# Attention plus ternary feed-forward on one core: the weight stage in another order

## Chip, cores and metric

One Trainium2 chip, one of its cores. The metric is the device time of one execution in microseconds, as the median of several runs. TensorE does the matmuls and transposes (PE in the profile; its weight loads are PEld), VectorE is DVE, ScalarE is ACT, GpSimd is POOL, and SyncE (SP) issues the transfers from HBM.

## What is computed

For 8 x 1024 tokens of 512 numbers: a layer norm, then attention with 16 heads and a feed-forward layer whose weights are made ternary, both added to the input. The weights' part of the reference is this:

```python
def ternarize_weights(w):
    gamma = jnp.mean(jnp.abs(w))
    return jnp.sign(jnp.round(w / (gamma + EPS))) * gamma
...
h = bitlinear(x, w_fc)
h = jax.nn.gelu(h, approximate=False)
return bitlinear(h, w_proj)
...
x = x + _L0_attn_ref(xn, W_qkv, W_o) + _L0_ffn_ref(xn, w_fc, w_proj)
```

So a ternary weight is +1 above a threshold, -1 below its negative and 0 between; the threshold is half of the mean absolute value of the whole matrix. `w_fc` (2048 x 512) is called the up weight here, `w_proj` (512 x 2048) the down weight, `W_o` (512 x 512) the output weight.

## The kernel before

Three stages follow one another, each in a block of its own with a barrier of all engines between: `weight_stage`, which prepares the weights once and takes about the first 74 us; `token_stage`, a loop over 16 tiles of 512 tokens with the projections and the feed-forward layer; and `attention_output_stage`. Each engine runs its own list of instructions in the order in which the code issues them, and semaphores tie the lists together. The change touches `weight_stage` alone.

The weight stage transposes the qkv weight on TensorE and splits it into a high and a low half-precision part (ScalarE makes the high part, VectorE the low part). Meanwhile SP has issued the loads of the first tile of x, and of the up weight in four pieces of 1 MB; then it waits for the qkv transposes (the output weight takes over their buffer) and issues the output weight and the down weight in four pieces (lines 136 to 146).

From there on, the steps that this document speaks of:

- *Up threshold.* ScalarE takes the absolute values of each of the four up pieces with a running sum per partition (`fc_sum`, line 363). TensorE adds the 128 partial sums by a matmul with ones (`add_parts(0)`, line 324), and VectorE makes the threshold of it (`thresholds(0)`, lines 209 to 212).
- *x of the first tile.* VectorE normalises it (line 255), TensorE transposes it (line 304), ScalarE copies the high part (line 384) and VectorE subtracts to get the low part (line 266).
- *Up masks and blocks.* VectorE compares each of the four pieces with the threshold, above (line 215) and below (line 216). TensorE turns 16 blocks: `difference`, eight matmuls with the identity and its negative (lines 311 and 312), into one of three PSUM buffers; ScalarE copies each block out (`fc_out`, line 375). A block waits until the copy three before it has freed its buffer.
- *Down threshold.* ScalarE's four Abs sums of the down pieces (`proj_sum`, line 370), TensorE's `add_parts(1)`, VectorE's `thresholds(1)`.
- *Output weight.* VectorE takes its maximum per partition (line 260), Pool the maximum over partitions (line 166), VectorE a scale of it (lines 270 to 272). TensorE transposes it in 16 matmuls (line 339), ScalarE makes the high part (line 400) and VectorE the low part (line 278).
- *Down masks and blocks.* As for the up weight, in four pieces (lines 221 and 222) and 16 blocks, copied by ScalarE (line 403); after each block TensorE adds a column sum of the block two before it (`column_sum`, line 317). The end of the stage is VectorE's copy of the column sums (line 286).

The order on TensorE is: x transposes, `add_parts(0)`, 16 up blocks, output weight, `add_parts(1)`, 16 down blocks. The waits that hold the order together around the change are few:

```python
def proj_sum(k):
    act.wait_ge(ld_proj[k], 16)
    if k:
        act.wait_ge(parts, 4 + k)
...
def add_parts(k):
    pe.wait_ge(parts, 4 * k + 4)
...
def proj_piece(k):
    dve.wait_ge(full16, 4 * (k + 1))
```

`full16` counts finished blocks and `out16` copied ones, `tern` finished pairs of masks, `parts` finished Abs sums, `reduced` Pool's maxima.

## Time and profile before

| | us |
|---|---|
| median of 3 runs | 3299.98 (3299.77 to 3300.56) |
| the profiled execution | 3298.3 |
| its span, first to last instruction | 3296.5 |
| TensorE busy in the span | 3230.9 (98%) |
| VectorE busy | 2433.6 (74%) |
| ScalarE busy | 1992.1 (60%) |
| Pool busy | 1828.3 (55%) |
| first matmul of the token stage | at 74.41 |
| mean granted TensorE clock | 0.985 of full |

Times in a timeline are counted from the first instruction of the span. A row has the start, the duration, the engine, the line of the kernel, the operation with what it writes and reads, and how often it follows itself; in brackets stands how long the engine had been idle before, and what released it. The granted clock is given as a share of full: 1.00 is 2.4 GHz and 0.50 is 1.2 GHz.

### The profile page before, as it was taken

What the parts mean: (1) busy time and instruction counts of PE and PEld (TensorE: products, weight loads), DVE (VectorE), ACT (ScalarE), POOL (GpSimd) and SP (SyncE); (2) the same over time, 40 slices, a digit from 0 to 9 for tenths busy, and PEclk for the clock granted to TensorE, in tenths of its full rate; (3) what the DMA queues carried; (4) which work ended last, traced back from release to release, by engine and by line L of the source; (5) the groups of instructions that cost most, each with busy time, mean ns of one, the idle gap of its engine ahead of it and who ended that gap; (6) DMA issues with size and microseconds to landing.
All of it is one profiled execution on the core that took longest, in us unless ns stands there. A gap on an engine that the chain in (4) does not pass through costs nothing.

```text
span 3296.5 us, 73574 instructions
## 1 busy us (share of the span) xinstructions
PE 3230.9 (98%) x30468; PEld 1552.7 (47%) x30468; DVE 2433.6 (74%) x3472; ACT 1992.1 (60%) x2969; POOL 1828.3 (55%) x659
## 2 busy tenths in 40 slices
PE   5999999999999999998999999999999999999899
PEld 4444444444444444442444444444444444544344
DVE  6777666666666777667888888888888888888544
ACT  6444443444444444440888888888888888888711
POOL 0333322323233333320888988988988998898800
PEclk8999999999999999996999999999999999999999
DMA  4132222222222223224443443344343343332296
GB/s 179 77 84 102 77 90 82 85 92 75 97 70 100 61 103 83 103 56 86 76 77 74 87 79 78 77 86 78 71 90 76 73 85 80 75 82 61 75 340 233
DMA packets 376191, 309.36 MB, mean 94 GB/s; under 512 B 300800, under 2 KB 317184, under 8 KB 365568
## 3 DMA queue, kind: packets, MB, share of 16 engines
q1 hardware_dynamic: 375872, 304.69, 34.5%
q8 instruction: 251, 4.11, 0.5%
q14 instruction: 68, 0.56, 0.1%
HBM read 96.99 MB, written 139.46 MB: 72 GB/s over the span
## 4 chain that ended last, share of the span: by engine, by line
PE 49%; issue 1%; DVE 1%; POOL 1%; DMA 1%; ACT 1%; SPq 0%; POOLq 0%; ACTq 0%; DVEq 0%
PE es_for_maxima_and_scores L1204 27%; PE outputs L1225 13%; PE misc L1259 6%; PE es_for_maxima_and_scores L1300 3%; DVE half_maxima L1135 1%; POOL probs_sum L1051 1%; ACT probs L1083 0%; DMA k_stackT<-attention_scratch 0%; PE misc L1242 0%; DMA q_stackT<-stack_scratch 0%; POOL out_normed L1058 0%; DVE q_stackT L1158 0%; ACT k_stackT L1094 0%; ACT k_stackT L1089 0%; DMA q_stackT<-maxima_rows 0%
## 5 line engine op out<-in xcount | busy, mean ns | idle before, releaser
L1135 DVE TENSOR_REDUCE half_maxima<-es_for_maxima_and_scores 128x1 f32<-128x512 f32 x2048 | 1275.8, 683 | 249.0 <-PE es_for_maxima_and_scores L1204 233.3
L1083 ACT ACTIVATE probs<-es_for_maxima_and_scores,scalars 128x512 f32<-128x512 f32 x2048 | 1248.2, 696 | 316.2 <-PE es_for_maxima_and_scores L1204 312.7
L1051 POOL TENSOR_TENSOR probs_sum<-probs_sum,probs 128x2048 f32<-128x2048 f32 x224 | 1026.3, 4582 | 23.8 <-POOL probs_sum L1051 0.4
L1204 PE MATMUL es_for_maxima_and_scores<-k_stackT,q_stackT 96*32 96x512 f16 x8192 | 852.9, 389 | 11.9 <-DMA q_stackT<-stack_scratch 11.1
L1204 PE MATMUL es_for_maxima_and_scores<-q_stackT,k_stackT 98*32 98x512 f16 x8192 | 841.7, 384 | 9.3 <-issue 6.9
L1225 PE MATMUL outputs<-probs,v_rows 128*32 128x512 f32 x4096 | 539.2, 594 | 2.2 <-ACT probs L1083 0.8
L525 POOL TENSOR_TENSOR gelu_sum<-gelu_sum,gelu_out 128x1024 f32<-128x1024 f32 x96 | 254.6, 2652 | 451.8 <-ACT gelu_out L696 451.8
L1204 PEld LDWEIGHTS es_for_maxima_and_scores<-q_stackT,k_stackT 98*32 98x32 f16 x8192 | 327.4, 137 | 348.7 <-ACT probs L1083 108.2
L1051 POOL TENSOR_TENSOR probs_sum<-probs 128x2048 f32<-128x2048 f32 x64 | 293.2, 4581 | 225.8 <-ACT probs L1083 225.8
L1204 PEld LDWEIGHTS es_for_maxima_and_scores<-k_stackT,q_stackT 96*32 96x32 f16 x8192 | 245.7, 96 | 313.1 <-DVE half_maxima L1135 174.8
L758 PE MATMUL psA<-tile_xh,ternary_fcT 128*128 128x512 f16 x1024 | 388.1, 379 | 1.1 <-PEq L87 1.1
L758 PE MATMUL psA<-tile_xl,ternary_fcT 128*128 128x512 f16 x1024 | 388.1, 379 | 0.0
L770 PE MATMUL psC<-ternary_projT,h_lo 128*128 128x512 f16 x1024 | 388.1, 379 | 0.0
L770 PE MATMUL psC<-ternary_projT,h_hi 128*128 128x512 f16 x1024 | 388.0, 379 | 0.0
L696 ACT ACTIVATE gelu_out<-psA,scalars 128x1024 f32<-128x1024 f32 x128 | 142.5, 1114 | 344.5 <-PE psA L758 344.5
L525 POOL TENSOR_TENSOR gelu_sum<-gelu_out 128x1024 f32<-128x1024 f32 x16 | 41.0, 2566 | 514.0 <-ACT gelu_out L696 514.0
L593 DVE TENSOR_SCALAR h_hi<-gelu_out,scalars 128x1024 f16<-128x1024 f32 x128 | 186.8, 1459 | 158.5 <-ACT gelu_out L696 154.8
L734 PE MATMUL psB<-wqkvT_hi,tile_xh 128*128 128x512 f16 x768 | 291.1, 379 | 0.0
L734 PE MATMUL psB<-wqkvT_lo,tile_xh 128*128 128x512 f16 x768 | 291.1, 379 | 0.0
L734 PE MATMUL psB<-wqkvT_hi,tile_xl 128*128 128x512 f16 x768 | 291.1, 379 | 0.0
L676 ACT ACTIVATE hi_hi_lo_hi_rows<-psB,tile_rc 128x1024 f16<-128x1024 f32 x192 | 213.9, 1114 | 127.4 <-PE psB L734 127.4
L654 ACT CAST tile_xh<-psB 128x512 f16<-128x512 f32 x60 | 32.2, 588 | 314.5 <-PE psB L724 314.5
(162 smaller groups left out, 3344.5 us busy)
## 6 DMA issues: line engine op xcount, KB each, us to landing
stack_scratch<-hi_hi_lo_hi_rows SPq DMA_DIRECT2D x32, 1536.0 KB, 5.1
stack_scratch<-hi_hi_lo_hi_rows SPq DMA_DIRECT2D x32, 576.0 KB, 6.0
v_scratch<-v_rows_out SPq DMA_DIRECT2D x32, 576.0 KB, 6.9
tile_xs<-in_L_attn_x SPq DMA_DIRECT2D x16, 1024.0 KB, 4.8
x_plus_ffn_scratch<-tile_xs SPq DMA_DIRECT2D x16, 1024.0 KB, 3.9
v_rows<-v_scratch SPq DMA_DIRECT2D x32, 512.0 KB, 4.4
inverse_denominators<-denominators_scratch SPq DMA_DIRECT2D x256, 64.0 KB, 2.0
attention_scratch<-out_normed SPq DMA_DIRECT2D x64, 256.0 KB, 2.0
```

The costliest lines, as they stand in the source:

```text
L525: nc.gpsimd.tensor_tensor(gacc[:], g[:, 0, :] if j == 1 else gacc[:], g[:, j % 4, :], ALU.add).then_inc(g_added, 1)
L593: nc.vector.tensor_scalar(hh[:, pair, :], gj, S["inv1"], None, ALU.mult).then_inc(hh_ready, 1)
L676: nc.scalar.activation(stack[:, i % 2, heads, 0:2, :], rows.unsqueeze(2).to_broadcast([P, BANK // DH, 2, DH]), ACT.Copy, scale=rc[:, s, i: ...
L734: last = nc.tensor.matmul(psB[:, u % 2, :], xx[:, s, c, i * P:(i + 1) * P], keep[ww][:, c, cols], start=(k == 0), stop=(k == len(terms) - 1))
L758: last = nc.tensor.matmul(psA[:, 2 * (j % 2) + b, :], w, xx[:, s, c, :], start=(c == 0 and k == 0), stop=(c == CD - 1 and k == 1))
L770: last = nc.tensor.matmul(psC[:, i % 2, :], h[:, f, i * P:(i + 1) * P], keep["t2T"][:, f, :], start=(f == 0 and k == 0), stop=(f == CF - 1 ...
L1051: nc.gpsimd.tensor_tensor(acc[:, hf], pr[:, 0] if j == 1 else acc[:, hf], pr[:, j], ALU.add).then_inc(added, 1)
L1083: nc.scalar.activation(pr[:, w % 8, h, :], psS[:, bank(g, HG * w + h), :], ACT.Exp, scale=keep["scal"]["escale"]).then_inc(exp_done, 1)
L1135: nc.vector.tensor_reduce(mx[:, slot(n, 2), h, t, kh:kh + 1], psX[:, bank(n, r), :], axis=AX.X, op=ALU.max).then_inc(max_done, 1)
L1204: last = nc.tensor.matmul(out[q:q + 32, :], stationary[:, q:q + 32], moving, start=start, stop=stop)
L1225: last = nc.tensor.matmul(psO[32 * h:32 * h + 32, :], v[:, slot(g, 2), h, i, :], pr[:, w % 8, h, :], start=(i == 0), stop=(i == KT_N - 1))
L1259: last = nc.tensor.matmul(psM[32 * h:32 * h + 32, :], keep["ones32"][:, 0:32], part[:, h, :], start=(k == 0), stop=(k == steps - 1))
```

## The change

The order of the weight stage is written anew on four engines; no instruction is added or taken away. On SP the down weight is issued right behind the up weight, and the output weight last, still behind the wait for the qkv transposes. On TensorE `add_parts(0)` goes ahead of the x transposes, `add_parts(1)` between up blocks 10 and 11, and the output weight's transposes between down blocks 7 and 8. On ScalarE each of the later Abs sums goes four copies earlier, and the output weight's high parts stand between down copies 7 and 8. On VectorE the maximum of the output weight is taken after the first pair of down masks, its scale after the second pair, and its low parts after the fourth.

```diff
+        SUMS_AT = 11
...
-            sp.wait_ge(full32, N32)
-            sp.dma_start(wo, W_o.rearrange("(j p) d -> p j d", p=P)).then_inc(ld_o, 16)
             rows = w_proj.rearrange("(j p) f -> p j f", p=P)
             for k in range(4):
                 sp.dma_start(wproj[:, k], rows[:, k]).then_inc(ld_proj[k], 16)
+            sp.wait_ge(full32, N32)
+            sp.dma_start(wo, W_o.rearrange("(j p) d -> p j d", p=P)).then_inc(ld_o, 16)
...
-            dve.wait_ge(ld_o, 16)
-            nc.vector.tensor_reduce(sums[:, 1:2], wo, axis=AX.XY, op=ALU.max, apply_absolute_value=True).then_inc(summed, 1)
             thresholds(0, S["gamma1"])
...
+            thresholds(1, S["gamma2"])
+            proj_piece(0)
+            dve.wait_ge(ld_o, 16)
+            nc.vector.tensor_reduce(sums[:, 1:2], wo, axis=AX.XY, op=ALU.max, apply_absolute_value=True).then_inc(summed, 1)
+            proj_piece(1)
             dve.wait_ge(reduced, 2)
...
-            thresholds(1, S["gamma2"])
-            proj_piece(0)
+            proj_piece(2)
+            proj_piece(3)
             dve.wait_ge(wo_scaled, 1)
...
-            for k in (1, 2, 3):
-                proj_piece(k)
...
+            def output_weight():
+                pe.wait_ge(ld_o, 16)
+                for c in range(CD):
+                    pe.wait_ge(xl_ready, c + 1)
+                    for r in range(4):
+                        last = nc.tensor.transpose(ps[:, c, r * P:(r + 1) * P], wo[:, r, c * P:(c + 1) * P], id32[:])
+                    last.then_inc(wo_full, 1)
...
+            add_parts(0)
             pe.wait_ge(x2_ready, 1)
...
-            add_parts(0)
             for u in range(CF):
+                if u == SUMS_AT:
+                    add_parts(1)
...
-            add_parts(1)
             for f in range(CF):
+                if f == 8:
+                    output_weight()
...
             proj_sum(0)
+            proj_sum(1)
             for u in range(4):
                 fc_out(u)
-            proj_sum(1)
+            proj_sum(2)
             for u in range(4, 8):
                 fc_out(u)
-            proj_sum(2)
-            for u in range(8, 12):
+            proj_sum(3)
+            for u in range(8, CF):
                 fc_out(u)
-            proj_sum(3)
-            for u in range(12, CF):
-                fc_out(u)
...
+            for f in range(8):
+                proj_out(f)
             act.wait_ge(wo_scaled, 1)
...
+            for f in range(8, CF):
+                proj_out(f)
```

`proj_out(f)` is the old loop's body under a name; `difference`, `column_sum` and `add_parts` stand further up in the new file, unchanged.

ScalarE before, from the x copies (`tile_xh`) to the end of the stage; the Abs sums read `wproj_rows`, the up copies write `ternary_fcT`, the down copies `ternary_projT`, the output weight's high parts `woT_hi`:

```order
L384 CAST tile_xh<-weight_psum 128x512 x4
L370 ACTIVATE wqkv_rows,per_partition<-wproj_rows 128x2048
L375 CAST ternary_fcT<-weight_psum 128x512 x4
L370 ACTIVATE wqkv_rows,per_partition<-wproj_rows 128x2048
L375 CAST ternary_fcT<-weight_psum 128x512 x4
L370 ACTIVATE wqkv_rows,per_partition<-wproj_rows 128x2048
L375 CAST ternary_fcT<-weight_psum 128x512 x4
L370 ACTIVATE wqkv_rows,per_partition<-wproj_rows 128x2048
L375 CAST ternary_fcT<-weight_psum 128x512 x4
L400 ACTIVATE woT_hi<-weight_psum,wo_scale 128x512 x4
L403 CAST ternary_projT<-weight_psum 128x512 x16
```

And ScalarE in the changed kernel:

```order
L390 CAST tile_xh<-weight_psum 128x512 x4
L376 ACTIVATE wqkv_rows,per_partition<-wproj_rows 128x2048 x2
L381 CAST ternary_fcT<-weight_psum 128x512 x4
L376 ACTIVATE wqkv_rows,per_partition<-wproj_rows 128x2048
L381 CAST ternary_fcT<-weight_psum 128x512 x4
L376 ACTIVATE wqkv_rows,per_partition<-wproj_rows 128x2048
L381 CAST ternary_fcT<-weight_psum 128x512 x8
L404 CAST ternary_projT<-weight_psum 128x512 x8
L411 ACTIVATE woT_hi<-weight_psum,wo_scale 128x512 x4
L404 CAST ternary_projT<-weight_psum 128x512 x8
```

Two Abs sums now stand ahead of the first up copies and the fourth one ahead of the last eight; the output weight has moved from in front of the down copies into their middle.

VectorE before, from the last two steps of the down threshold (`thresholds`) to the second pair of down masks; the masks write `above_threshold` and `wproj_rows`, the output weight's low parts `woT_lo`:

```order
L211 TENSOR_SCALAR thresholds<-scalars 128x1 [waits vector_step]
L212 TENSOR_SCALAR thresholds<-thresholds 128x1 [waits vector_step]
L221 TENSOR_SCALAR above_threshold<-wproj_rows,thresholds 128x2048 [waits full16,vector_step]
L222 TENSOR_SCALAR wproj_rows<-wproj_rows,thresholds 128x4x512
L278 SCALAR_TENSOR_TENSOR woT_lo<-weight_psum,wo_scale,woT_hi 128x512 [waits wo_hi,wo_scaled]
L278 SCALAR_TENSOR_TENSOR woT_lo<-weight_psum,wo_scale,woT_hi 128x512 [waits wo_hi] x3
L221 TENSOR_SCALAR above_threshold<-wproj_rows,thresholds 128x2048 [waits full16]
L222 TENSOR_SCALAR wproj_rows<-wproj_rows,thresholds 128x4x512
```

And VectorE in the changed kernel, from the last step of the threshold to the third pair of masks:

```order
L213 TENSOR_SCALAR thresholds<-thresholds 128x1 [waits vector_step]
L222 TENSOR_SCALAR above_threshold<-wproj_rows,thresholds 128x2048 [waits full16,vector_step]
L223 TENSOR_SCALAR wproj_rows<-wproj_rows,thresholds 128x4x512
L271 TENSOR_REDUCE per_partition_sums<-wqkv_rows 128x1 [waits loaded_o]
L222 TENSOR_SCALAR above_threshold<-wproj_rows,thresholds 128x2048 [waits full16]
L223 TENSOR_SCALAR wproj_rows<-wproj_rows,thresholds 128x4x512
L274 TENSOR_SCALAR wo_scale<-over_partitions 128x1 [waits reduced]
L275 RECIPROCAL wo_scale<-wo_scale 128x1 [waits vector_step]
L276 TENSOR_TENSOR scalars<-scalars,wo_scale 128x1
L222 TENSOR_SCALAR above_threshold<-wproj_rows,thresholds 128x2048 [waits full16]
L223 TENSOR_SCALAR wproj_rows<-wproj_rows,thresholds 128x4x512
```

The output weight's reduce now stands between the first and the second pair of masks and the wait for Pool's maximum between the second and the third, where the four low parts stood between the first and the second.

## Rows read from the trace of the kernel before

**Rows 1.** Chain that ended last, shares of the span by engine, from the page.

```profile
PE 49%; issue 1%; DVE 1%; POOL 1%; DMA 1%; ACT 1%; SPq 0%; POOLq 0%; ACTq 0%; DVEq 0%
```

**Rows 2.** Timeline of VectorE: start us, duration us, instruction [idle before and releaser].

```profile
31.63 2.28 DVE L260 TENSOR_REDUCE per_partition_sums<-wqkv_rows 128x1 f32<-128x2048 f32 x1
...
35.71 0.16 DVE L209 TENSOR_REDUCE over_partitions<-colsum_psum 128x1 f32<-128x4 f32 x1 [1.79 <-PE colsum_psum L324]
...
55.73 0.16 DVE L209 TENSOR_REDUCE over_partitions<-colsum_psum 128x1 f32<-128x4 f32 x1 [6.89 <-PE colsum_psum L324]
...
56.82 1.29 DVE L221 TENSOR_SCALAR above_threshold<-wproj_rows,thresholds 128x2048 f16<-128x2048 f32 x1 [0.36 <-DVE thresholds L212]
...
59.21 2.72 DVE L278 SCALAR_TENSOR_TENSOR woT_lo<-weight_psum,wo_scale,woT_hi 128x512 f16<-128x512 f32 x4
...
61.85 1.28 DVE L221 TENSOR_SCALAR above_threshold<-wproj_rows,thresholds 128x2048 f16<-128x2048 f32 x1
...
73.39 0.69 DVE L286 COPY ternary_proj_sums<-colsum_psum 128x512 f32<-128x512 f32 x1 [3.83 <-PE colsum_psum L317]
```

**Rows 3.** Timeline of TensorE's matmuls, 46 to 80 us.

```profile
53.19 0.23 PE L311 MATMUL weight_psum<-id,above_threshold 128*128 128x128 f16 x1 [1.75 <-ACT ternary_fcT L375]
...
53.65 1.92 PE L339 MATMUL weight_psum<-id,wqkv_rows 128*128 128x128 f32 x16
...
55.41 0.28 PE L324 MATMUL colsum_psum<-per_partition,ones 128*128 128x4 f32 x2
...
59.36 0.23 PE L311 MATMUL weight_psum<-id,above_threshold 128*128 128x128 f16 x1 [3.67 <-DVE wproj_rows L222]
...
64.38 0.23 PE L311 MATMUL weight_psum<-id,above_threshold 128*128 128x128 f16 x1 [1.00 <-DVE wproj_rows L222]
...
72.12 0.59 PE L317 MATMUL colsum_psum<-ternary_projT,ones 128*128 128x512 f16 x2
```

**Rows 4.** Timeline of ScalarE, 19 to 100 us.

```profile
29.45 0.27 ACT L363 ACTIVATION_READ_ACCUMULATOR above_threshold<-wfc_rows 128x1 f32 x1
...
35.97 1.91 ACT L370 ACTIVATE wqkv_rows<-wproj_rows 128x2048 f16<-128x2048 f32 x1
...
39.94 0.58 ACT L375 CAST ternary_fcT<-weight_psum 128x512 f16<-128x512 f32 x1 [1.97 <-PE weight_psum L312]
...
44.89 2.04 ACT L375 CAST ternary_fcT<-weight_psum 128x512 f16<-128x512 f32 x4
...
50.58 1.99 ACT L370 ACTIVATE wqkv_rows<-wproj_rows 128x2048 f16<-128x2048 f32 x1
...
52.40 0.27 ACT L370 ACTIVATION_READ_ACCUMULATOR wqkv_rows<-wproj_rows 128x1 f32 x1
...
54.38 2.54 ACT L400 ACTIVATE woT_hi<-weight_psum,wo_scale 128x512 f16<-128x512 f32 x4
```

**Rows 5.** Windows: busy us of PE, PEld, DVE, ACT, POOL; clock, DMA share, GB/s.

```profile
40.00:42.00 2.00, 2.00 (x22) 2.00 (x20) 2.00 (x4) 1.46 (x3) 0.00 (x0) 0.50 0.03 8
...
43.00:59.00 16.00, 7.64 (x107) 6.77 (x104) 8.61 (x15) 13.92 (x23) 0.00 (x0) 1.00 0.01 2
...
59.80:63.00 3.20, 3.20 (x30) 2.89 (x27) 3.20 (x5) 1.75 (x3) 0.00 (x0) 0.50 0.00 0
...
1540.00:1572.00 32.00, 31.25 (x229) 7.09 (x229) 31.06 (x54) 4.15 (x7) 0.00 (x0) 0.50 0.27 40
```

**Rows 6.** Load issues on SP, and landing times of the down weights.

```profile
3.28 9.81 SPq L141 DMA_DIRECT2D wfc_rows<-in_L_ffn_w_fc  x4
...
21.71 1.93 SPq L146 DMA_DIRECT2D wproj_rows<-in_L_ffn_w_proj  x4
...
DMA to landing us min/median/max: 8.4/11.4/14.4
```

**Rows 7.** Timeline of Pool, 19 to 100 us.

```profile
29.57 0.20 POOL L188 TENSOR_TENSOR tile_rc<-tile_sm,powers_and_epsilons 128x4 f32<-128x4 f32 x1
...
37.44 1.54 POOL L166 PARTITION_ALL_REDUCE over_partitions<-per_partition_sums  x1 [7.68 <-issue]
```

More of the change, by code:

```diff
@@ L298, in _ @@
                 last.then_inc(full32, 1)
-            pe.wait_ge(x2_ready, 1)
-            for c in range(CD):
-                pe.wait_ge(free32, N32)
-                for i in range(4):
-                    last = nc.tensor.transpose(ps[:, c, i * P:(i + 1) * P], x2[:, i, c * P:(c + 1) * P], id32[:])
-                last.then_inc(t_full, 1)
             def difference(u, plus, minus):
@@ L327, in _ @@
             add_parts(0)
+            pe.wait_ge(x2_ready, 1)
+            for c in range(CD):
+                pe.wait_ge(free32, N32)
+                for i in range(4):
+                    last = nc.tensor.transpose(ps[:, c, i * P:(i + 1) * P], x2[:, i, c * P:(c + 1) * P], id32[:])
+                last.then_inc(t_full, 1)
             for u in range(CF):
+                if u == SUMS_AT:
+                    add_parts(1)
                 j, c = divmod(u, CD)
@@ L333, in _ @@
                 difference(u, [above[:, 4 * j + r, cols] for r in range(4)], [fc_below[:, 4 * j + r, cols] for r in range(4)])
-            pe.wait_ge(ld_o, 16)
-            for c in range(CD):
-                pe.wait_ge(xl_ready, c + 1)
-                for r in range(4):
-                    last = nc.tensor.transpose(ps[:, c, r * P:(r + 1) * P], wo[:, r, c * P:(c + 1) * P], id32[:])
-                last.then_inc(wo_full, 1)
-            add_parts(1)
             for f in range(CF):
+                if f == 8:
+                    output_weight()
                 k, q = divmod(f, 4)
@@ L400, in _ @@
                 nc.scalar.activation(keep["woh"][:, c, :], ps[:, c, :], ACT.Copy, scale=wo_scale[:, 0:1]).then_inc(wo_hi, 1)
-            for f in range(CF):
-                act.wait_ge(full16, CF + f + 1)
-                nc.scalar.copy(keep["t2T"][:, f, :], pst[:, (CF + f) % 3, :]).then_inc(out16, 1)
+            for f in range(8, CF):
+                proj_out(f)
 def token_stage(nc, x_v, stack_dram, v_dram, yx_dram, keep):
```

3 lines of the change are left out of this document (added).

## The prediction

> **What bounds the kernel now.** I read the chain of waits first, then the weight stage in order of time on each engine. The chain lies on TensorE for almost half of the span and on nothing else for more than 1% [rows 1]; it repeats the token and attention stages, which this change leaves alone. No stage overlaps the next: each begins behind a barrier of all engines, so what the weight stage saves or loses moves everything behind it by as much. The end of the weight stage is VectorE's copy of the column sums, at 73.39 [rows 2].
>
> Followed back from there: from TensorE's first matmul of the second down piece, at 64.38, it works without a gap to 72.12 [rows 3], twelve blocks at about 0.66 us (7.74 us and the one column sum still missing, over 12). That piece waited for VectorE's masks, which started at 61.85 [rows 2], behind the first piece's masks (56.82) and four instructions of the output weight (59.21). The masks need the down threshold, begun at 55.73 after VectorE had idled 6.89 us [rows 2] for TensorE's sum over partitions at 55.41 [rows 3]. So the bound from 48 to 56 us is the way to that sum: ScalarE finishes the fourth Abs sum at 52.40 + 0.27 = 52.67 [rows 4], but TensorE adds the parts only behind the last up block and 16 transposes of the output weight (53.65 for 1.92 us [rows 3]). ScalarE itself is busy 13.92 of 16 us there [rows 5]: between 44.89 and 54.38 five groups, each one Abs sum or four copies, follow one another at 1.90 us [rows 4].
>
> **The change, part by part.**
>
> *Up threshold.* VectorE's reduce of the output weight (31.63, 2.28 us) goes away from in front of it, and TensorE adds the parts ahead of the x transposes; they are ready at 29.45 + 0.27 = 29.72 [rows 4]. The threshold then starts at 31.63 and not at 35.71 [rows 2], 4.08 us earlier, and so do all up masks. This alone is worth nothing: ScalarE is in the x copies until 35.97 [rows 4] and then does two Abs sums in place of one. The second waits for the first one's parts, so it starts at 35.97 + 2.09 = 38.06 and ends at 39.97, where the first up copy starts today (39.94 [rows 4]). What the masks gain is that three blocks wait in PSUM by then.
>
> *ScalarE to the fourth Abs sum.* From 39.97: copies 0 to 3, 1.90, with the fourth waiting for its block. TensorE idles over 3 us before that block, and its clock stood at half there today (0.50 in 40 to 42 [rows 5]); a block at half rate is 0.85 long, so I add 0.25 (bounds: 0 at full rate, 0.6 if the next four copies are caught too). Then the third sum, copies 4 to 7, and the fourth sum starts at 39.97 + 3 x 1.90 + 0.25 = 45.92, not at 50.58 [rows 4]. Its parts are there 2.09 later, at 48.01. TensorE now takes them between up blocks 10 and 11; weight load and matmul to VectorE take some 0.4 (55.41 to 55.73 is 0.32 [rows 3, 2], plus the load). The down threshold starts at 48.45: **7.3 us earlier**. VectorE is free by then (up masks end about 44.4).
>
> *Between down pieces 0 and 1.* The reduce comes in (2.2 us; it takes 2.28 alone), the four low parts of the output weight go out (59.21 to 61.85, 2.64 [rows 2]): **0.4 us gained**. The output weight itself is then loaded last. Its transfer waits for nothing new, and the same 13 MB must land; the last transfer today lands by 23.64 + 14.4 = 38.0 [rows 6], and the reduce starts near 52. Covered by 14 us. The down weights move ahead and land sooner, so the Abs sums are covered better.
>
> *Output weight between pieces 1 and 2.* Its 16 transposes, in TensorE's slack today, now stand in the gapless stretch: **1.8 us lost** (16 at 0.11; 1.92 is the whole span of the group [rows 3]). ScalarE's four high parts (2.54 [rows 4]) stand ahead of copy 8, so the column sum of block 8 waits some **0.2**. The third and fourth masks, and the four low parts behind them, are done before TensorE comes for them (1.7 and 2 us to spare); VectorE ends 2.7 us before the last column sum.
>
> *Sum.* -7.3 - 0.4 + 1.8 + 0.2 = **-5.7 us**; the copy at 73.39 falls to 67.7. Against the profiled execution (3298.3 us, span 3296.5) that is 3292.6. The median of the runs, 3299.98, is 1.7 us above this execution, so I forecast **3294.3 us** for it. Known bounds: 0.45 us better at full clock, 0.35 worse if the half-rate stretch lasts: 3293.8 to 3294.7.
>
> A measurement of this kernel tells 0.2%, or 6.6 us, from no change: the line runs at 3293.4, close under the forecast.
>
> **A first rule against the change.** VectorE needs the maximum over partitions at 56.5. Today the Pool instruction for it starts 7.68 us after Pool's last work, though its input was there at 33.9 [rows 7, 2]: something is made ready first, and it starts when Pool has finished its small steps (29.57 + 0.20), so after the change it is over 14 us before the input comes. The Trainium skill, GPSIMD Engine Reference, section Instruction dispatch, says that the first call to a freshly loaded kernel also pays an IRAM load of approximately 6 us. By that rule, if the load began only with the call, the time would be that of the fourth rival; by the row, where the wait counts from the end of the earlier work, nothing is lost.
>
> **The rivals.**
>
> *More than the forecast* (0.23): the gain passes 6.6 us. The full clock through the up copies makes 6.15, and the half-rate stretch at the start of the attention stage (0.50 from 1540 to 1572, TensorE busy 31.25 of 32 [rows 5]) may end at an earlier point of the work, as its end need not move with the kernel. If half of a stretch like 59.8 to 63.0 is saved there at most, up to 1.6. Time 3292.0 to 3293.3, 3292.6 in the middle. Against: the same can go the other way.
>
> *Clock* (0.19): TensorE now idles about 2.3 us between down pieces 0 and 1. Today it stayed at full rate over gaps of 1.75 us (53.19) and fell after 3.67 (59.36) [rows 3, 5]; 2.3 lies nearer the first, so I take full rate. If it falls, 3.2 us [rows 5] pass at half rate on the path and cost up to 1.7: 3296.0. [...]
>
> *It buys less than its order says* (0.05): the transfers of the down weights share the engines with the up weights, ScalarE's fourth up sum ends late, and the parts matmul, now ahead of the x transposes, holds them up; each microsecond of that delays the x copies, and ScalarE behind them, by as much. With 3 us lost so, 3297.3. Against: each megabyte landed behind the one before it.
>
> *Slower* (0.03): Pool makes ready only when the input comes, near 54.3. Then the maximum is there at 54.3 + 7.7 + 1.5 = 63.5 [rows 7], not before 56.5, and VectorE stands 7.0 us with pieces 2 and 3 behind the wait, TensorE idles 5 us before block 8 and restarts at half rate. Less what is idle anyway it costs 6.8: 3301.1. It decides from a maximum later than 56.5, and passes today's time from about 62.5.
>
> **How the numbers follow.** The forecast has the remaining 0.50. From the noise of the runs (3299.77 to 3300.56) and the half-rate stretches its own range is 3293.2 to 3295.6. The range of 3292.0 to 3297.0 holds it, the clock rival and most of the larger gain. Faster by over 0.2%: the first rival and 0.06 of the forecast, 0.29. Slower by over 0.2% takes a stall beyond the fourth rival: 0.02. Within: 0.69.
>
> **What would show it.** The down threshold near 48.4 and the fourth Abs sum near 45.9; the first down block near 51.9, the second piece near 56.7, the output weight's transposes behind block 7 without a gap, the copy near 67.7. Wrong if VectorE waits for Pool ahead of the third masks, if the clock of 56 to 60 is half, or if the gain in the weight stage isn't found at the end of the span.

## The result and the profile after

| | us |
|---|---|
| before, median of 19 runs | 3299.77 (3297.78 to 3300.82) |
| changed, median of 19 runs | 3293.46 (3291.13 to 3296.43) |
| ratio | 0.9982, 95% interval 0.9974 to 0.9989 |
| the profiled execution of the change | 3293.14 (before 3298.3) |
| its span | 3291.4 (before 3296.5) |
| copy of the column sums | 68.62 (before 73.39) |
| from that copy to the end of the span | 3222.8 (before 3223.1) |
| mean granted TensorE clock | 0.986 (before 0.985) |

The medians lie 6.3 us apart (3.6 to 8.6 by the interval), and the two profiled spans 5.1 us. Of those, 4.77 us are gained before the copy that ends the weight stage and 0.3 behind it.

VectorE in the weight stage of the changed kernel, as a timeline with the columns of [rows 2]:

```profile
29.52 1.92 DVE L256 TENSOR_SCALAR wqkv_rows<-tile_xs,tile_mv,tile_sm 128x512 f32<-128x512 f32 x4 [2.72 <-POOL tile_rc L189]
31.34 0.15 DVE L210 TENSOR_REDUCE over_partitions<-colsum_psum 128x1 f32<-128x4 f32 x1
...
48.18 0.16 DVE L210 TENSOR_REDUCE over_partitions<-colsum_psum 128x1 f32<-128x4 f32 x1 [4.04 <-PE colsum_psum L327]
...
48.95 1.29 DVE L222 TENSOR_SCALAR above_threshold<-wproj_rows,thresholds 128x2048 f16<-128x2048 f32 x1
...
51.34 2.28 DVE L271 TENSOR_REDUCE per_partition_sums<-wqkv_rows 128x1 f32<-128x2048 f32 x1
53.54 1.28 DVE L222 TENSOR_SCALAR above_threshold<-wproj_rows,thresholds 128x2048 f16<-128x2048 f32 x1
54.73 1.28 DVE L223 TENSOR_SCALAR wproj_rows<-wproj_rows,thresholds 128x2048 f16<-128x2048 f32 x1
56.08 0.15 DVE L274 TENSOR_SCALAR wo_scale<-over_partitions 128x1 f32<-128x1 f32 x1
...
61.86 2.73 DVE L282 SCALAR_TENSOR_TENSOR woT_lo<-weight_psum,wo_scale,woT_hi 128x512 f16<-128x512 f32 x4 [0.59 <-ACT woT_hi L411]
...
68.62 0.69 DVE L288 COPY ternary_proj_sums<-colsum_psum 128x512 f32<-128x512 f32 x1 [3.58 <-PE colsum_psum L312]
```

The down threshold stands at 48.18 where it stood at 55.73 [rows 2]. VectorE's normalising of x ended at 29.80 + 1.92 = 31.72 before, by this row of the kernel before:

```profile
29.80 1.92 DVE L255 TENSOR_SCALAR wqkv_rows<-tile_xs,tile_mv,tile_sm 128x512 f32<-128x512 f32 x4 [3.10 <-POOL tile_rc L188]
```

In the changed kernel it ended at 29.52 + 1.92 = 31.44. This end moves by about a microsecond from one execution to the next (31.3 to 32.4 over all traces here), and everything in the stage moves with it, so from here on times are also given **from that point on**: the threshold went from 24.01 to 16.74, the copy from 41.67 to 37.18. Counted so, the stage gains 4.49 us in this execution.

ScalarE of the changed kernel, to be read beside [rows 4]:

```profile
35.68 1.91 ACT L376 ACTIVATE wqkv_rows<-wproj_rows 128x2048 f16<-128x2048 f32 x1
...
37.78 1.91 ACT L376 ACTIVATE wqkv_rows<-wproj_rows 128x2048 f16<-128x2048 f32 x1
...
39.69 1.54 ACT L381 CAST ternary_fcT<-weight_psum 128x512 f16<-128x512 f32 x3
41.38 0.59 ACT L381 CAST ternary_fcT<-weight_psum 128x512 f16<-128x512 f32 x1 [0.15 <-PE weight_psum L307]
41.86 1.91 ACT L376 ACTIVATE wqkv_rows<-wproj_rows 128x2048 f16<-128x2048 f32 x1
...
45.66 1.95 ACT L376 ACTIVATE wqkv_rows<-wproj_rows 128x2048 f16<-128x2048 f32 x1
47.48 0.23 ACT L376 ACTIVATION_READ_ACCUMULATOR wqkv_rows<-wproj_rows 128x1 f32 x1
...
61.07 2.42 ACT L411 ACTIVATE woT_hi<-weight_psum,wo_scale 128x512 f16<-128x512 f32 x4
```

The fourth Abs sum starts at 45.66, 4.92 us earlier than before, and TensorE's sum over partitions no longer stands behind anything. The second sum starts 2.10 behind the first one, and the fourth of the up copies waits 0.15 for its block.

TensorE's matmuls in the same stretch, beside [rows 3]:

```profile
40.31 0.29 PE L306 MATMUL weight_psum<-id,above_threshold 128*128 128x128 f16 x1 [3.28 <-ACT ternary_fcT L381]
...
47.76 0.39 PE L327 MATMUL colsum_psum<-per_partition,ones 128*128 128x4 f32 x2 [1.28 <-ACT wqkv_rows L376]
...
51.48 0.23 PE L306 MATMUL weight_psum<-id,above_threshold 128*128 128x128 f16 x1 [0.68 <-DVE wproj_rows L223]
...
56.07 0.23 PE L306 MATMUL weight_psum<-id,above_threshold 128*128 128x128 f16 x1 [2.19 <-DVE wproj_rows L223]
...
56.53 0.54 PE L312 MATMUL colsum_psum<-ternary_projT,ones 128*128 128x512 f16 x1
...
57.71 0.63 PE L312 MATMUL colsum_psum<-ternary_projT,ones 128*128 128x512 f16 x1
...
60.38 1.91 PE L321 MATMUL weight_psum<-id,wqkv_rows 128*128 128x128 f32 x16
...
68.19 0.39 PE L312 MATMUL colsum_psum<-ternary_projT,ones 128*128 128x512 f16 x1 [0.25 <-ACT ternary_projT L404]
```

Read the durations of the column sums: 0.38 is the full rate (as in the last row), 0.63 the half rate. TensorE idles 2.19 us before the second down piece, begins it at full rate, and the clock falls within some 0.6 us of the restart. The windows (columns as in [rows 5]) show it:

```profile
57.00:60.00 3.00, 3.00 (x25) 2.45 (x24) 3.00 (x4) 1.49 (x3) 0.00 (x0) 0.50 0.00 0
60.00:64.00 4.00, 4.00 (x48) 3.56 (x45) 3.41 (x6) 3.51 (x7) 0.00 (x0) 1.00 0.00 0
```

So the stretch from 57 to 60 ran at 1.2 GHz and the next at 2.4. From the second piece to the copy passed 68.62 - 56.07 = 12.55 us. Pool's one instruction, beside [rows 7]:

```profile
53.84 2.21 POOL L167 PARTITION_ALL_REDUCE over_partitions<-per_partition_sums  x1 [24.36 <-DVE per_partition_sums L271]
```

It began 0.22 us after its input was complete (51.34 + 2.28 = 53.62), behind 24.36 us without work, and was released by that input. Its maximum came at 53.84 + 2.21 = 56.05; VectorE, done with the second masks at 54.73 + 1.28 = 56.01, took it at 56.08.

### The profile page after: what moved, and what is told of

Same layout as the page of the kernel before. It is cut to its first block, busy times and chain, and to the rows that moved or that the text cites. A ratio compares the mean times of both kernels' runs of the same rounds, so it can differ in the third digit from the quotient of the medians.

```text
span 3291.4 us, 73574 instructions
## 1 busy us (share of the span) xinstructions
PE 3231.0 (98%) x30468; PEld 1554.3 (47%) x30468; DVE 2432.6 (74%) x3472; ACT 1993.3 (61%) x2969; POOL 1829.7 (56%) x659
## 4 chain that ended last, share of the span: by engine, by line
PE 49%; issue 1%; DVE 1%; POOL 1%; ACT 1%; DMA 1%; SPq 0%; POOLq 0%; ACTq 0%; DVEq 0%
PE es_for_maxima_and_scores L1214 27%; PE outputs L1235 13%; PE misc L1269 6%; PE es_for_maxima_and_scores L1310 3%; DVE half_maxima L1145 1%; POOL probs_sum L1061 1%; ACT probs L1093 0%; DMA k_stackT<-attention_scratch 0%; PE misc L1252 0%; DMA q_stackT<-stack_scratch 0%; POOL out_normed L1068 0%; DVE q_stackT L1168 0%; ACT k_stackT L1104 0%; ACT k_stackT L1099 0%; DMA q_stackT<-maxima_rows 0%
```

## The experiments

My theory: the gain is the earlier down threshold, from ScalarE's order and the place of the second sum over partitions; the output weight's moves cost about as much as they give; the clock costs 1.65 us where it falls. The rivals: that the up threshold or the order of the loads carries the gain, and that the fall of the clock belongs to the new order and comes every time. All edits are against the changed kernel unless it is said otherwise. Times are of the profiled execution. Where the threshold or the copy is not given as a row, it is counted from the end of the normalising of x. "The second down piece" stands for the start of its first matmul.

### The sum over partitions in its old place

```diff
             for u in range(CF):
-                if u == SUMS_AT:
-                    add_parts(1)
...
+            add_parts(1)
             for f in range(CF):
```

> The changed kernel with one part undone: the second parts matmul stands behind all 16 up blocks again, no longer between blocks 10 and 11. Path theory (the gain comes from the earlier start of the down threshold): the last up block ends near 50.9, the parts matmul lets VectorE begin the threshold near 51.3 in place of 48.18, and everything behind it is 3.1 us later: column-sum copy near 71.7 in place of 68.62, time near 3296.6. Rival (ScalarE's order alone makes the gain; where TensorE takes the sum does not matter, because down blocks must wait for up blocks anyway): copy within 0.5 us of 68.62, time near 3293.5.

```profile
51.72 0.16 DVE L210 TENSOR_REDUCE over_partitions<-colsum_psum 128x1 f32<-128x4 f32 x1 [6.61 <-PE colsum_psum L327]
...
54.88 2.28 DVE L271 TENSOR_REDUCE per_partition_sums<-wqkv_rows 128x1 f32<-128x2048 f32 x1
...
70.51 0.69 DVE L288 COPY ternary_proj_sums<-colsum_psum 128x512 f32<-128x512 f32 x1 [2.61 <-PE colsum_psum L312]
```

These are VectorE's rows of this kernel. The threshold comes at 51.72 - 32.39 = 19.33 and the copy at 38.12; in the profile of the changed kernel in which the clock didn't fall (the fifth experiment) they are 16.99 and 35.78. Both are late by the same 2.34 us: what the threshold loses reaches the end whole. The 3.1 us of the expectation were not reached, but the two executions differ in something else as well: here no up copy waited for a block at half rate, and the fourth Abs sum came at 46.35 - 32.39 = 13.96 where it came at 14.51. From that sum to the threshold pass 5.37 us instead of 2.48, so the place of the matmul itself costs some 2.9. Median 3295.67, ratio to before 0.9991 (0.9982 to 1.0), where the changed kernel has 0.9982 to 0.9985. The place of that one matmul is worth 40 to 50% of the stage's gain of 5.89 us (fifth experiment).

### The up sum behind the x transposes

```diff
-            add_parts(0)
             pe.wait_ge(x2_ready, 1)
...
+            add_parts(0)
             for u in range(CF):
```

> The changed kernel with one part undone: the first parts matmul stands behind the x transposes again. Path theory: the up threshold starts near 35.4 in place of 31.34, the up masks come 4 us later, but ScalarE only asks for the first up block at 39.69 after its second Abs sum; the first block is ready near 39.6, the next two just behind it at the pace of the block, so the down threshold moves by 0 to 0.9 us and the time by as much: 3293.5 to 3294.4. Rival (the 4 us of the up threshold are part of the gain): down threshold 3 to 4 us later, time 3296.5 to 3297.5.

The up threshold went from 31.34 to 36.03, the down threshold came at 49.76 - 32.03 = 17.73, 0.74 later than in the fifth experiment, and the copy at 70.20 - 32.03 = 38.17. This execution had the fall of the clock too, with 12.55 us from the second piece to the copy, so it is compared with the first profile of the changed kernel: 37.18, 0.99 earlier. Median 3294.10, ratio 0.9987 (0.9978 to 0.9996), which doesn't tell it from the changed kernel. The reason is in ScalarE: the first up copies follow one another at 0.85 us, each waiting 0.27 for its block, where in the changed kernel three blocks wait for them.

### The output weight's maximum ahead of the down threshold

```diff
-            thresholds(1, S["gamma2"])
-            proj_piece(0)
             dve.wait_ge(ld_o, 16)
             nc.vector.tensor_reduce(sums[:, 1:2], wo, axis=AX.XY, op=ALU.max, apply_absolute_value=True).then_inc(summed, 1)
+            thresholds(1, S["gamma2"])
+            proj_piece(0)
```

> The changed kernel with one more move: VectorE's maximum of the output weight goes from between down pieces 0 and 1 to the idle 4 us ahead of the down threshold (44.1 to 48.18). Path theory: the second down piece starts 2.2 us earlier (near 53.9 in place of 56.07), without a gap on TensorE behind the first piece, so the clock stays at full over the down blocks too: blocks 0 to 7 run from 51.5 to 56.8, the output weight's transposes to 58.6, blocks 8 to 15 to 63.7, copy near 64.9 in place of 68.62, time near 3289.7. If only the clock mattered, half of this: copy near 67.2. Rival (TensorE's work of blocks and transposes binds from the first piece on, VectorE has time to spare): copy within 0.5 us of 68.62, time near 3293.5.

The reduce goes into the stretch in which VectorE idles anyway; the threshold stays at 16.75, the second piece is ready before TensorE asks for it, and TensorE works from the first down block (52.23) to the last without a gap.

```profile
65.53 0.69 DVE L288 COPY ternary_proj_sums<-colsum_psum 128x512 f32<-128x512 f32 x1 [2.77 <-PE colsum_psum L312]
```

The copy is at 65.53 - 32.18 = 33.35, 2.43 earlier than in the fifth experiment. Median 3290.15, ratio 0.9974 (0.9964 to 0.9985).

### The output weight's transposes into the gap

```diff
             for f in range(CF):
-                if f == 8:
+                if f == 4:
                     output_weight()
```

> The changed kernel with TensorE's 16 transposes of the output weight moved from ahead of down block 8 to ahead of block 4, into the 2.2 us in which it waits for the second masks; ScalarE keeps its order. Path theory: the 1.8 us leave the gapless stretch and the clock does not fall, blocks 4 to 7 run from 56.07 to 58.7; then ScalarE's four high parts (2.4 us, in front of copy 8) make TensorE wait for a free buffer until 62.4, and the copy comes near 67.0 in place of 68.62: time near 3291.9. Rival a (the transposes cost nothing where they are, VectorE's third and fourth masks bind): copy within 0.5 us of 68.62. Rival b (ScalarE is no bound there): copy near 65.5, time near 3290.4.

The gap before the second piece shrinks from 2.19 to 0.45 and the clock is 1.00 throughout. The copy, at 35.31, is only 0.47 earlier than in the fifth experiment: ScalarE's high parts stay between copies 7 and 8 and now bind, as its rows show.

```profile
56.82 2.57 ACT L404 CAST ternary_projT<-weight_psum 128x512 f16<-128x512 f32 x4 [2.45 <-PE weight_psum L307]
59.28 2.43 ACT L411 ACTIVATE woT_hi<-weight_psum,wo_scale 128x512 f16<-128x512 f32 x4
61.57 4.78 ACT L404 CAST ternary_projT<-weight_psum 128x512 f16<-128x512 f32 x8
```

From 56.82 on ScalarE works in one piece, and TensorE's column sum of the block at the seam waits 1.27 us for it. Median 3292.31, ratio 0.9980 (0.9971 to 0.9989).

### The changed kernel once more

No edit; the question is whether the clock falls in every execution.

> The changed kernel as it is, once more, beside the others of this call, to see whether the fall of the clock at the second down piece (0.50 from 57 to 60 us in its first profile) belongs to it. Path theory: from the first block of the second down piece to the column-sum copy 12.5 us with the fall, 10.9 without it (the undone sum of the first experiment showed 10.90), nothing between; the threshold to the second piece 7.9 us as before. Over many executions both lengths should turn up, so its times spread wider than those of the kernel before: about 1.7 us more. Rival: the fall comes in every execution alike and the spread has another cause.

VectorE's threshold and last copy (the normalising of x ended at 31.30), TensorE's matmul that ends the gap, and the window of this profile that answers to the fallen one:

```profile
48.29 0.16 DVE L210 TENSOR_REDUCE over_partitions<-colsum_psum 128x1 f32<-128x4 f32 x1 [4.27 <-PE colsum_psum L327]
...
67.08 0.69 DVE L288 COPY ternary_proj_sums<-colsum_psum 128x512 f32<-128x512 f32 x1 [2.61 <-PE colsum_psum L312]
```

```profile
56.18 0.23 PE L306 MATMUL weight_psum<-id,above_threshold 128*128 128x128 f16 x1 [2.19 <-DVE wproj_rows L223]
```

```profile
57.00:60.00 3.00, 3.00 (x39) 2.69 (x37) 3.00 (x3) 2.64 (x5) 0.00 (x0) 1.00 0.00 0
```

The same gap of 2.19 us, and the clock stays at 1.00: 39 matmuls in a window that held 25. From the second piece to the copy 10.90 us pass instead of 12.55, and the copy is at 35.78 from the normalising on, 5.89 us ahead of before. So the order alone does not bring the fall: with one and the same kernel it came in one execution and not in the other. Whether the chip has a part in it is open: the second experiment, with the fall, ran on another chip than this one, and the chip of the first profile is not on record. Its price is 12.55 - 10.90 = **1.65 us**. Median 3293.19 over 11 runs, ratio 0.9985 (0.9976 to 0.9994).

### The gap filled with other work

```diff
-            def output_weight():
+            def output_weight(real=True):
...
-                    last.then_inc(wo_full, 1)
+                    if real:
+                        last.then_inc(wo_full, 1)
...
             for f in range(CF):
+                if f == 4:
+                    output_weight(False)
                 if f == 8:
                     output_weight()
```

> The changed kernel with 16 more transposes on TensorE: the output weight is also transposed ahead of block 4, into the 2.2 us gap, with a result that nobody uses; the real ones stay ahead of block 8. Clock theory: TensorE has work through the gap, the clock stays at full, the second piece starts when it did and from there to the copy are 10.9 us in place of 12.55: the time is 1.7 us below that of an execution of the changed kernel with the fall, and equal to one without it; the spread of the runs gets narrower. Rival (the length of that stretch comes from something else than the clock, such as ScalarE's high parts): 12.5 us as in the changed kernel, or more.

The 16 transposes run twice, the first time for nothing, into the gap:

```profile
54.79 1.91 PE L321 MATMUL weight_psum<-id,wqkv_rows 128*128 128x128 f32 x16
57.15 0.23 PE L306 MATMUL weight_psum<-id,above_threshold 128*128 128x128 f16 x1 [0.45 <-DVE wproj_rows L223]
```

The clock is 1.00 from 54 to 64, the copy at 35.78, to the hundredth that of the fifth experiment: the added work costs nothing. That it is what keeps the clock is not shown by one execution, since the clock also stayed in the fifth experiment, with the gap. The runs lie closer together (standard deviation 0.88 against 1.46 of the same kernel without it), as they should if the clock no longer falls in some of them; but the tenth experiment, which has no gap of this length, spreads by 1.81, so the spread has other causes too. The median, 3293.20 with ratio 0.9983 (0.9974 to 0.9992), is that of the fifth experiment. Its profile gives a part of the reason: the rest of the program took 3225.0 there against 3222.2. Why it did is open; see the last section.

### The loads in their old order

```diff
+            sp.wait_ge(full32, N32)
+            sp.dma_start(wo, W_o.rearrange("(j p) d -> p j d", p=P)).then_inc(ld_o, 16)
             rows = w_proj.rearrange("(j p) f -> p j f", p=P)
             for k in range(4):
                 sp.dma_start(wproj[:, k], rows[:, k]).then_inc(ld_proj[k], 16)
-            sp.wait_ge(full32, N32)
-            sp.dma_start(wo, W_o.rearrange("(j p) d -> p j d", p=P)).then_inc(ld_o, 16)
```

> The changed kernel with one part undone: SP issues the output weight ahead of the four down pieces again. Path theory: the loads are covered on both sides, the first down piece lands by 30.1 and its Abs sum starts at 35.7, so every later start stays as it is counted from the x transposes: same time as the changed kernel of this call within its noise of about 1 us. Rival (the earlier load of the down weights makes part of the gain): ScalarE's second Abs sum waits for its piece, the down threshold 1 us or more later.

The copy is at 66.95 - 31.58 = 35.37, not later than with the new order (35.78). The 0.41 between the two arise ahead of the threshold (16.58 against 16.99): there fewer up copies wait for blocks at half rate, and behind it both lengths, 7.89 and 10.90, are equal. So the clock ahead of the threshold alone can make single executions differ by some 0.4 us. Median 3292.17, ratio 0.9980 (0.9971 to 0.9989). The part of the change that its name begins with, the down weights ahead of the output weight, is worth nothing here. In this execution, too, the gap was 2.19 us and the clock stayed.

### All idle places used

The third experiment's edit; besides, the transposes of the output weight go between up blocks 2 and 3, where TensorE idles 3.28 us, and its four high parts singly between down copies.

```diff
             for u in range(CF):
+                if u == 3:
+                    output_weight()
                 if u == SUMS_AT:
                     add_parts(1)
...
             for f in range(CF):
-                if f == 8:
-                    output_weight()
...
+            for f in range(CF):
                 proj_out(f)
+                if f in (5, 7, 9, 11):
+                    c = (f - 5) // 2
+                    if c == 0:
+                        act.wait_ge(wo_scaled, 1)
+                    act.wait_ge(wo_full, c + 1)
+                    nc.scalar.activation(keep["woh"][:, c, :], ps[:, c, :], ACT.Copy, scale=wo_scale[:, 0:1]).then_inc(wo_hi, 1)
```

> The changed kernel with three more moves: VectorE's maximum of the output weight ahead of the down threshold (as in the third experiment), TensorE's 16 transposes of it ahead of up block 3, where TensorE idles over 3 us for a free buffer, and ScalarE's four high parts one by one behind down copies 5, 7, 9 and 11. Path theory: TensorE runs the 16 down blocks from the first pair of masks on without a gap and with nothing else between them, 16 blocks of 0.66 and the tail, so from the first block to the copy 11.6 us (the third experiment: 13.30), clock at full; the fourth up block does not wait at half rate either, 0.2 us. Against the third experiment 1.7 to 2.0 us less, against the changed kernel 5 to 6 us less. Rival (ScalarE, with copies and high parts, becomes the bound of the down blocks): from the first block to the copy 13 us or more.

TensorE's first down block, then VectorE's last copy, in this kernel:

```profile
51.64 0.23 PE L306 MATMUL weight_psum<-id,above_threshold 128*128 128x128 f16 x1 [0.69 <-DVE wproj_rows L223]
```

```profile
63.65 0.69 DVE L288 COPY ternary_proj_sums<-colsum_psum 128x512 f32<-128x512 f32 x1 [1.23 <-PE colsum_psum L312]
```

From the first down block to the copy pass 12.01 us (13.30 with the third experiment's edit alone). That is less than the 13 of the rival, but more than the 11.6 of the expectation; why is open. The copy is at 63.65 - 31.88 = 31.77, 9.9 us ahead of before, 5.4 ahead of the first profile of the changed kernel and 4.0 ahead of the fifth experiment (5 to 6 were expected). The median, 3288.34 against 3298.65 of before on the same chip, is 10.3 us lower: ratio 0.9970 (0.9959 to 0.9981). This version beats both kernels: its slowest execution (3290.19) is faster than the fastest of the changed kernel (3291.12 in the fifth experiment).

### Two edits alone, on the kernel before

```diff
             for u in range(CF):
+                if u == 11:
+                    add_parts(1)
...
-            add_parts(1)
             for f in range(CF):
...
             proj_sum(0)
-            for u in range(4):
-                fc_out(u)
             proj_sum(1)
-            for u in range(4, 8):
+            for u in range(4):
                 fc_out(u)
             proj_sum(2)
-            for u in range(8, 12):
+            for u in range(4, 8):
                 fc_out(u)
             proj_sum(3)
-            for u in range(12, CF):
+            for u in range(8, CF):
                 fc_out(u)
```

> The kernel before with two edits of the change alone: ScalarE's later Abs sums four copies earlier, and the second parts matmul between up blocks 10 and 11. Loads, up threshold and everything of the output weight stay as before, with its transposes and high parts between the up and the down blocks. Path theory (these two edits carry the whole gain, the moves of the output weight about cancel): counted from the end of the x normalising, the down threshold at 17.7 us (24.0 before, 16.7 to 17.0 in the changed kernel; the up threshold is late as in the second experiment), the second down piece behind the low parts near 27, and from there 9.0 to the copy as before, because the transposes are not among the down blocks: 36.1 in all, 5.6 less than the 41.7 of before and within 0.5 of the changed kernel without the fall of the clock (35.8): time near 3293. Rival (the output weight's moves are needed too, since its high parts on ScalarE hold up the down copies and its low parts the masks): 38 us or more, a gain below 4 us.

```profile
49.34 0.16 DVE L209 TENSOR_REDUCE over_partitions<-colsum_psum 128x1 f32<-128x4 f32 x1 [0.61 <-PE colsum_psum L324]
...
53.45 2.73 DVE L278 SCALAR_TENSOR_TENSOR woT_lo<-weight_psum,wo_scale,woT_hi 128x512 f16<-128x512 f32 x4 [0.53 <-ACT woT_hi L399]
...
67.64 0.69 DVE L286 COPY ternary_proj_sums<-colsum_psum 128x512 f32<-128x512 f32 x1 [3.83 <-PE colsum_psum L317]
```

With ScalarE's order and the place of the sum alone the copy is at 67.64 - 31.62 = 36.02: **5.65 of the 5.89 us**. Median 3293.95, ratio 0.9985 (0.9976 to 0.9994). All the rest of the change adds 0.24 in the stage, less than the 0.4 by which single executions differ (seventh experiment). The medians say the same: 5.43 us below before here, 5.46 in the fifth experiment. Against the fifth experiment the threshold is 0.73 later, the way from it to the second piece 9.28 instead of 7.89 us, and the way on to the copy 9.02 instead of 10.90: the earlier up threshold brings 0.7, and the output weight's moves give 1.39 and take 1.88.

### The up threshold alone, on the kernel before

```diff
-            dve.wait_ge(ld_o, 16)
-            nc.vector.tensor_reduce(sums[:, 1:2], wo, axis=AX.XY, op=ALU.max, apply_absolute_value=True).then_inc(summed, 1)
             thresholds(0, S["gamma1"])
...
             fc_piece(3)
+            dve.wait_ge(ld_o, 16)
+            nc.vector.tensor_reduce(sums[:, 1:2], wo, axis=AX.XY, op=ALU.max, apply_absolute_value=True).then_inc(summed, 1)
             dve.wait_ge(reduced, 2)
...
+            add_parts(0)
             pe.wait_ge(x2_ready, 1)
...
-            add_parts(0)
             for u in range(CF):
```

> The kernel before with only the up threshold earlier: the first parts matmul ahead of the x transposes, and VectorE's maximum of the output weight behind the up masks, in time that it idles before the down threshold. Path theory: ScalarE's order is that of before, with one Abs sum ahead of the first up copy, so the copies can start at 37.9 in place of 39.94, by 2.0 us, and whatever follows them on ScalarE, with the down threshold and the copy of the column sums, moves by up to 2.0 us: 39.7 to 41.0 from the x normalising to the copy (41.7 before), time 3297 to 3299.5 against the before of this call. Rival a (worth nothing by itself, as the forecast said of it in the changed kernel): 41.7, within 0.3. Rival b (worth its whole 4 us): 37.7.

```profile
38.18 2.04 ACT L375 CAST ternary_fcT<-weight_psum 128x512 f16<-128x512 f32 x4
40.08 1.95 ACT L370 ACTIVATE wqkv_rows<-wproj_rows 128x2048 f16<-128x2048 f32 x1
```

ScalarE takes the first four copies at 38.18 and not at 39.94 [rows 4], and they are over in 1.90 us. The copy of the column sums is at 70.65 - 32.03 = 38.62, 3.05 earlier than before. Median 3296.51, ratio 0.9991 (0.9982 to 1.0). The expectation, 39.7 to 41.0, missed this: it had the earlier start of the copies, but not their pace. Counted from the normalising of x, the first copy starts 2.07 earlier (6.15 against 8.22), and the four are over in 1.90 where they took 3.05 (39.94 to the end of ScalarE's fourth copy, 42.99). Of these 3.22 us, 3.18 arrive at the threshold (20.83 against 24.01) and 3.05 at the copy. Three microseconds alone and 0.7 on top of the other two edits: these gains don't add, since with those edits the second Abs sum stands in the hole in which ScalarE waited for the first block (1.97 us [rows 4]).

## Why the prediction came out as it did

- *The forecast.* 3294.3 against a median of 3293.46, on the line that the prediction drew at 0.2% (3293.4). Each term can be measured in the fifth experiment, where no clock falls: threshold 24.01 to 16.99, so -7.0 (forecast -7.3); from the threshold to the second piece 8.65 to 7.89, so -0.8 (-0.4); from there to the copy 9.01 to 10.90, so +1.9 (+1.8 and +0.2). Sum -5.9 (-5.7). In the first profile, where the clock falls, they are -7.3, -0.8 and +3.5, so -4.5. That the median came within 0.9 us of the forecast is in part luck: some executions lose 1.65 us that the forecast leaves out, and the medians differ by more than the stage gains in either profile. Nor do the terms carry the bound of 0.45 us "better at full clock" and the 6.15 of the first rival: the sum holds only 0.25 for the half rate.
- *The threshold.* Right in its mechanism, and within 0.3 us in its size: fourth sum 45.66 (forecast 45.92), threshold 48.18 (48.45), both early by about the 0.28 us by which x was ready earlier. The blocks at half rate cost 0.27 us (the first four copies with their wait take 2.17 us, from 39.69 to 41.86, where 1.90 is the pace without one), against a forecast of 0.25. In the fifth experiment they held up two groups of copies and cost 0.55, close to the bound of 0.6.
- *Between the pieces.* The reduce took 2.20 us (51.34 to 53.54) as forecast. The further 0.3 us come from the step from the threshold to the masks: 0.77 us (48.18 to 48.95) where it took 1.09 (55.73 to 56.82) [rows 2], as the wait of 0.36 in front of the masks is gone. I hadn't seen that. The wait is there, with 0.37, in both experiments on the kernel before (ninth and tenth), and in none on the changed kernel, so neither ScalarE's order nor the place of either sum removes it; what does is open.
- *The step that failed: "2.3 lies nearer the first, so I take full rate".* The gap was 2.19, and the clock fell in the first profile (and in the second experiment) and stayed in two others. The rival's "up to 1.7" is the price, measured at 1.65, but neither forecast nor rival holds for every execution: a gap whose length lies between the two rows that I weighed came out both ways in one and the same kernel. By the sign that the prediction itself set, a clock at half in 56 to 60, the first profile is against it. Rows that the prediction didn't have yet speak for a fall in the reach above 2.3 us: it came after 2.60 us (first experiment) and 2.81 (seventh), both ahead of the fourth up block. The Trainium skill, TensorE: Matmul & The Clock Gate, section HAM oscillation, describes a kernel whose waits between bursts of matmuls re-throttle the clock; those waits are longer than this gap. The gaps of 3.34 and 3.67 us here agree, and those of 2.19, 2.60 and 2.81 show that shorter ones can do it too.
- *"This alone is worth nothing".* Wrong as I put it for the up threshold. The sentence looked at the start of the first copy only, and that indeed stays (39.69 against 39.94). The pace of the four copies behind it was priced in the next step without crediting it; undoing the early sum costs 0.74 to 0.99 (second experiment), and alone it gives 3.05 (tenth).
- *Pool.* The slower rival is refuted: the instruction began 0.22 us after its input. The Trainium skill, GPSIMD Engine Reference, section Instruction dispatch, puts about 6 us on the first call to a freshly loaded kernel; no such time stands behind the input here, which fits a load that was over before it came. But I took 1.54 us for the instruction from one row [rows 7], and it took 2.21, so that the maximum came 0.04 us after VectorE was free for it. The last section gives a likely reason why that costs nothing more: the instruction ends with VectorE's masks.
- *The output weight in the gapless stretch.* Nearly as forecast: the transposes stand right behind block 7, and with the wait of a column sum for ScalarE they lengthen the way to the copy by 1.89 us (9.01 to 10.90; forecast 2.0). That the low parts would be done "before TensorE comes for them" held, though VectorE waited 0.59 for ScalarE's high parts; it still idled 3.58 before the last copy.
- *More than the forecast.* The rival named a stretch at half rate at the start of the attention stage that might end earlier. It did, in this profile:

```profile
1568.00:1572.00 4.00, 4.00 (x44) 1.49 (x40) 3.21 (x5) 3.17 (x6) 0.00 (x0) 0.53 0.80 58
```

```profile
1564.00:1568.00 4.00, 4.00 (x60) 1.82 (x56) 3.39 (x6) 3.34 (x7) 0.00 (x0) 0.84 0.37 36
```

The first window is of the kernel before, where the half rate lasts to about 1571.8 (a mean of 0.53 leaves 0.24 us at full rate); the second of the changed kernel, where it lasts to about 1565.3. Counted from the stage's first matmul (1520.41 and 1516.01) that is 51.4 and 49.3 us, which saves about 1 us of work at half rate. Yet the rest of the span is only 0.3 us shorter, and over the twelve traces this end lies anywhere from 49.3 to 52.5, also in kernels whose weight stage is alike. So it moves, but I can't ascribe its move to the change. Whether the medians' 6.3 us hold more than the 4.5 to 5.9 of the weight stage stays open: the interval of 3.6 to 8.6 covers both.

## What to carry to other kernels

Follow a late wait to the instruction that ends it, and ask what stands in front of that instruction in its own engine's list: one small matmul and the order of a few ScalarE groups made 5.65 of 5.89 us, and the other moves together 0.24, too little to tell from none. Work that has to go somewhere belongs in a stretch where its engine already idles; the same output weight cost 1.9 us in a gapless stretch of TensorE, and between two up blocks it didn't delay the threshold behind them (16.45 in the eighth experiment, 16.75 in the third). Look at what runs beside an instruction before taking its duration from one row, and treat a gap on TensorE of about 2 us as a possible fall of the clock, not as none.

## What the runs showed of the hardware

- *The same gap, two clocks.* After 2.19 us without matmuls the clock fell to 1.2 GHz in two of four profiled executions that had this gap, with 12.55 instead of 10.90 us behind it. Gaps of 1.96 us (ninth experiment) and of 1.75 [rows 3] kept it; gaps of 2.60 (first experiment), 2.81 (seventh), 3.34 (first) and 3.67 [rows 3] lost it. In all of these falls the first matmuls behind the gap still ran at full rate. What decides at 2.19 us is open.
- *Pool's reduction ends with VectorE's masks.* In the three kernels where VectorE idled behind its reduce, Pool's instruction took 0.38 us, as here in the tenth:

```profile
47.15 0.38 POOL L166 PARTITION_ALL_REDUCE over_partitions<-per_partition_sums  x1 [17.08 <-DVE per_partition_sums L268]
```

In the nine others VectorE was making masks, and it took 1.54 to 2.21 us and ended 0.03 to 0.04 behind the second mask of a pair, whatever its own start: at 56.05 in the changed kernel (second mask's end 56.01), at 38.98 before (37.67 + 1.28 = 38.95, a mask of the up weight). So it seems to be held until that pair is done, and its 2.21 us say where it started, not how much it has to do. The Trainium skill, GPSIMD Engine Reference, section Specifications, says that its SBUF interfaces are shared with VectorE and contended by some forms of VectorE's instructions; the traces agree for the masks, but no run here took the port by itself, so that this is the mechanism is argued and not shown.
- *The rest of the program isn't constant.* From the copy to the attention stage's first matmul every one of the twelve profiles took 1447.0 to 1448.0 us, but from there to the end 1774.4 (third experiment) to 1778.4 (tenth), with the same instructions. Two stretches at half rate there vary in length, the first by up to 3.2 us; they explain a part. The rest of the 4 us is open, and it is as large as the effects that the medians were to tell apart, so the conclusions above go by the weight stage's own rows.
